# Quantising the normed tokens earlier, and one expert product and one root later, in a two-layer decoder

## What was changed

Five moves, all in the second half. (1) TensorE turns the normed tokens of group n at step p = 1 instead of 5, in bank `pd` instead of `pe_` where a group m exists; the waits that keep `pe_` free go to the product with the quantised weight. (2) The first key sums, which write `pd`, wait until the quantising has read it. (3) VectorE quantises behind the scaling of the second query block (`scale_q(m, 1)`) instead of behind the sum of the fourth, from `pd`. (4) The sixth expert product (`experts(5)`) goes from step 8 to step 9, behind the second key sums. (5) ScalarE's root for the third norm stands behind the copy of the key sums (`keep_sums`) instead of in the p loop. In a pass without m the quantising keeps its place and bank.

```diff
--- before.py
+++ after.py
@@ -696,12 +696,14 @@
 
                 def turn_xn():
                     pe.wait_ge(xn_ready.sem, xn_ready.at(n, 1))
+                    if m is not None:
+                        pe.wait_ge(yz_kept.sem, yz_kept.at(m, 0))
+                    turn(pd, nrm, xn_turned)
+
+                def quantised():
+                    pe.wait_ge(xq_ready.sem, xq_ready.at(n, 1))
                     bank_free(gap_ready, f)
                     bank_free(cn_kept, m)
-                    turn(pe_, nrm, xn_turned)
-
-                def quantised():
-                    pe.wait_ge(xq_ready.sem, xq_ready.at(n, 1))
                     pe.wait_ge(between.sem, 1)
                     for t in range(TILES):
                         last = pe.matmul(pe_[:, t * P:(t + 1) * P], tT[:, t * P:(t + 1) * P], wq[:, :],
@@ -810,6 +812,8 @@
 
                 def key_sums(c, part):
 
+                    if c == 0 and part == 0 and n is not None:
+                        pe.wait_ge(xq_ready.sem, xq_ready.at(n, 1))
                     if c == 1 and part == 0:
                         pe.wait_ge(yz_kept.sem, yz_kept.at(m, 4))
                     for squared in (yk_squared_p, yk_squared_v):
@@ -947,6 +951,8 @@
                             if p == 3:
                                 turn_q(1)
                                 queries(m, 2)
+                        if n is not None and m is not None and c == 0 and p == 1:
+                            turn_xn()
                         if f is not None and c == 0:
                             if p == 2:
                                 turn_x5()
@@ -960,8 +966,6 @@
                             if p == 7:
                                 turn_q(3)
                         if n is not None and c == 0:
-                            if p == 5 and m is not None:
-                                turn_xn()
                             if p == 6:
                                 quantised()
                         if n is not None and c == 1:
@@ -972,7 +976,7 @@
                         if f is not None and c == 1:
                             if p == 5:
                                 experts(4, p1t_ready)
-                            if p == 8:
+                            if p == 9:
                                 experts(5, z1_kept)
                         if m is not None and p == 9:
                             values_y(4 * c)
@@ -1378,8 +1382,6 @@
                             if p == 6:
                                 query_root(m, 3)
                                 keep_q(2)
-                        if n is not None and c == 0 and p == 8:
-                            root_n(x3_stat, x3_rstd)
                         if n is not None and c == 1:
                             if p == 3:
                                 keep(p1t, pe_[:, :], p1_turned, p1t_ready)
@@ -1387,6 +1389,8 @@
                                 keep(z1, pe_[:, :], z1_made, z1_kept, bias=w("bv1"))
                     if m is not None:
                         keep_sums(c)
+                    if n is not None and c == 0:
+                        root_n(x3_stat, x3_rstd)
                     if m is not None:
                         keep_v(4 * c)
                     if f is not None and c == 0:
@@ -1884,7 +1888,8 @@
                 def quantise():
 
                     dve.wait_ge(xn_turned.sem, xn_turned.at(n, 1))
-                    own(dve.tensor_scalar(tT[:, :], pe_[:, :], ffs[:, 4:5], QB - 1e-5, ALU.mult, ALU.min))
+                    bank = pe_ if m is None else pd
+                    own(dve.tensor_scalar(tT[:, :], bank[:, :], ffs[:, 4:5], QB - 1e-5, ALU.mult, ALU.min))
                     dve.tensor_scalar(tT[:, :], tT[:, :], -QB + 1e-5, None, ALU.max).then_inc(xq_ready.sem, 1)
 
                 def sum_x3():
@@ -2028,6 +2033,8 @@
                     query_sum(m, 1)
                     keep_q(0)
                     scale_q(m, 1)
+                    if n is not None:
+                        quantise()
                     keep_q(1)
                     query_sum(m, 2)
                 if f is not None:
@@ -2035,7 +2042,7 @@
                 if m is not None:
                     scale_q(m, 2)
                     query_sum(m, 3)
-                if n is not None:
+                if n is not None and m is None:
                     quantise()
                 if m is not None:
                     keep_q(2)
```

## What the kernel has to compute

```python
# x is what the first layer's cross attention and its norm leave
xn = (x - mu) * rsqrt(var + LN_EPS) * ln_gamma + ln_beta
w_q = clip(round(weight / (beta + EPS)), -1.0, 1.0)
gamma = max(abs(xn))                                  # over all tokens
xq = clip(xn * QB / gamma, -QB + EPS, QB - EPS)       # QB = 128
x = layernorm(x + (xq @ w_q) * (gamma * beta / QB))   # third norm: x3
...
# second layer's cross attention (queries from the context, 16 heads of 64)
qn = rmsnorm(q, qn_g) * scale
kn = rmsnorm(k, kn_g)                                 # k of tokens and context
attn = softmax(qn @ kn^T)
...
# mixture of experts
y = einsum('bsd,eod->bseo', inputs, We) + be
out = einsum('bseo,bse->bso', y, cw)
```

## Where the time went without the edit

| quantity | before |
|---|---|
| median of 3 runs | 2649.81 us (2649.77 to 2651.06) |
| the profiled execution's own time | 2655.46 us |
| span of the profile | 2653.7 us |
| PE (TensorE matmul) busy | 2443.6 us, 92% |
| DVE (VectorE) busy | 1840.2 us, 69% |
| ACT (ScalarE) busy | 1350.5 us, 51% |
| POOL (GpSimd) busy | 558.7 us, 21% |
| chain that ended last, by engine | PE 62%, DVE 30%, ACT 6%, issue 2% |
| granted TensorE clock, mean | 0.979 of full speed |

### Profiler output for the unedited kernel

The page is one execution under the profiler, slowest core; times in us unless marked ns, Lnnn a source line. Parts: engine busy times, 40 slices in busy tenths (PEclk is TensorE's granted clock), DMA queues, the critical chain, the costliest instruction groups (busy, mean ns, idle before and its releaser), DMA issues.

```text
span 2653.7 us, 74534 instructions
## 1 busy us (share of the span) xinstructions
PE 2443.6 (92%) x32626; PEld 1574.6 (59%) x32626; DVE 1840.2 (69%) x4237; ACT 1350.5 (51%) x2355; POOL 558.7 (21%) x504
## 2 busy tenths in 40 slices
PE   7999999999999975999999999999999999999997
PEld 4666666666666653565565565565565565565564
DVE  4877888887887874566676676676676676676655
ACT  3545555555555542655555555555555555555552
POOL 1232222222233232112112112112112012012010
PEclk9999999999999985999999999999999999999998
DMA  2000000000000000000000000000000000000000
GB/s 74 10 14 10 10 10 10 10 10 10 14 10 14 6 34 21 6 2 10 2 10 9 2 10 9 2 10 9 2 9 10 2 10 9 2 10 10 2 6 9
DMA packets 29267, 28.23 MB, mean 11 GB/s; under 512 B 1288, under 2 KB 26128, under 8 KB 28560
## 3 DMA queue, kind: packets, MB, share of 16 engines
q1 hardware_dynamic: 28944, 23.47, 2.9%
HBM read 19.27 MB, written 4.19 MB: 9 GB/s over the span
## 4 chain that ended last, share of the span: by engine, by line
PE 62%; DVE 30%; ACT 6%; issue 2%; POOL 0%; DMA 0%; SPq 0%; DVEq 0%; POOLq 0%; ACTq 0%
PE pa L835 6%; PE pb L870 5%; PE pa L889 4%; PE pc L808 4%; PE pe L930 4%; PE pc L855 3%; PE pd L881 3%; PE pd L499 3%; PE pa L432 3%; PE pc L436 2%; PE pb L525 2%; PE pc L471 2%; PE pa L450 2%; PE pc L788 2%; DVE small L1870 2%; DVE st L1937 2%
## 5 line engine op out<-in xcount | busy, mean ns | idle before, releaser
L1590 POOL TENSOR_TENSOR sq<-kt 128x512 f32<-128x512 f32 x128 | 133.2, 1040 | 682.8 <-ACT kt L1308 508.2
L835 PE MATMUL pa<-wts,vblk 128*128 128x512 f32 x512 | 245.8, 602 | 0.0
L1497 POOL TENSOR_TENSOR va<-va,small 128x1024 f32<-128x1024 f32 x64 | 121.7, 1902 | 576.4 <-DVE small L1675 576.4
L1955 DVE TENSOR_TENSOR st<-pc,small 128x1024 f32<-128x1024 f32 x128 | 155.7, 1217 | 83.6 <-PE pc L855 69.2
L1329 ACT ACTIVATE st<-st,small 128x1024 f32<-128x1024 f32 x128 | 146.7, 1146 | 117.6 <-DVE st L1955 117.6
L2010 DVE SCALAR_TENSOR_TENSOR y<-pe,small,y 128x128 f32<-128x128 f32 x420 | 147.2, 350 | 72.2 <-PE pe L930 59.4
L855 PEld LDWEIGHTS pc<-qt,kt 64*64 64x64 f32 x8192 | 131.1, 134 | 73.7 <-issue 46.5
L870 PE MATMUL pb<-va,st 128*64 128x65 f32 x4096 | 151.6, 225 | 11.8 <-DVE sq L1966 11.4
L835 PEld LDWEIGHTS pa<-wts,vblk 128*128 128x128 f32 x512 | 91.7, 190 | 118.8 <-issue 103.3
L1323 ACT ACTIVATE va<-pa 128x1024 f32<-128x1024 f32 x128 | 129.8, 1014 | 58.6 <-PE pa L835 58.6
L870 PEld LDWEIGHTS pb<-va,st 128*64 128x64 f32 x4096 | 134.2, 137 | 41.2 <-issue 18.9
(11 more groups left out here) (355 smaller groups left out, 5301.3 us busy)
## 6 DMA issues: line engine op xcount, KB each, us to landing
x_in<-x SPq DMA_DIRECT2D x16, 256.0 KB, 2.9
c_in<-ctx_t SPq DMA_DIRECT2D x16, 256.0 KB, 2.7
c_in<-ctx SPq DMA_DIRECT2D x16, 256.0 KB, 3.1
out<-zx SPq DMA_DIRECT2D x15, 256.0 KB, 2.4
wts<-weights_b SPq DMA_DIRECT2D x1, 2048.0 KB
wts<-weights_a SPq DMA_DIRECT2D x1, 1032.0 KB, 6.3
wts<-weights_a SPq DMA_DIRECT2D x1, 1024.0 KB, 9.4
wts<-weights_a SPq DMA_DIRECT2D x1, 961.0 KB
```

Source lines behind the costliest of these rows:

```text
L835: last = pe.matmul(pa[:, 512 * h:512 * h + 512], kvt[:, b, :], w("yv", 512 * h, 512 * h + 512), start=True, stop=True)
L1955: dve.tensor_tensor(st[:, b % 2, :].rearrange("p (e a n) -> p e a n", e=2, n=S), pc[:, :].rearrange("p (e a n) -> p e a n", e=2, n=S), by_ ...
```

## On the chip

Run time went down by 1.6%.

The changed kernel takes 2607.68 us (median of 4 runs, 2605.85 to 2610.12), the one before 2650.25 us (median of 4 runs). The ratio is 0.984, 95% interval 0.9823 to 0.9857: faster, by 42.6 us.

What follows compares the result with a forecast made beforehand. In the second half TensorE is nearly always busy, but the chain of waits was taken to run through VectorE; 30 us (15 passes) plus 12 us (14 passes) off 2649.8 gave 2608 us, range 2598 to 2628.

Steps and rivals of the forecast that it cites:

- The early place has room for the quantising: Behind the second query block's scaling: VectorE's 3.21 us of holes should fit about 2.02 us of quantising work.
- The slower case: Turned tokens reach VectorE only after its holes: 2.3 us a pass lost, 15 passes, about 2685 us; chance of slower 0.05.
- The quantising takes 2.0 us a pass off its old place: Between the fourth query block's sum and scaling: removing both instructions saves 2.0 us in each of 15 passes, 30 us.
- the fourth block's root or a copy on ScalarE: Possible next limit once the quantising leaves its old place; part of the gain may be lost there, no size given.
- The 1.27 us were taken for the instruction's own price: Old place, fourth block: 0.75 us and 1.27 us of quantising stand on the chain, counted as 2.0 us saved a pass.
- The root's move is no extra gain: ScalarE's copy of the sums goes at once, not behind a 1.98 us wait; no added gain, lets the 2.0 us survive.
- The expert product: Sixth expert product's 0.87 us wait is filled by key sums; the projection behind starts 0.87 us earlier, 14 passes, 12 us.
- The sum: Quantising's 30 us plus the expert product's 12 us: 42 us off 2649.8, so 2608 us.

## Afterwards

### Why the prediction came out right, and where its steps did not

The forecast was 2608 us and the kernel took 2607.68 us. The direction and two mechanisms were right, that the quantising fits in VectorE's holes and that the key sums fill the expert product's wait; of the three moves the first was priced too high and the second at nothing, and the two errors nearly cancelled. The measured cause of the 42.6 us: each of three moves (the quantising with its turn and bank, the root for the third norm, the sixth expert product) takes a wait or a piece of work off the chain of a pass, and the period, the time of one of the 14 full passes, falls from 99.18 to 96.12 us. The quantising moved alone gives 1.48 us, the root alone 0.74 us and the expert product alone 0.82 us; together 3.04 us, against 3.06 us with all of them.

- **The early place has room for the quantising: right.** It was said that VectorE has 3.21 us of holes behind the second query block's scaling for 2.02 us of work, and that TensorE's turn of the tokens falls into a wait of its own. In the changed kernel the normed tokens are turned by 1720.90 and taken at 1724.19, the copy behind them starts without idle time, and the following sum of squares waits 2.02 us as before. The work took less than forecast, 1.21 us from its start to its end, so the first hole of 1.19 us nearly sufficed; whether 2.02 us would have fitted was not tested. TensorE's next wait, for the second block's scaling, shrank from 1.60 to 1.27 us, and the turn behind it starts 8.33 us into the pass against 8.32 us before. The slower case, in which the tokens come late, did not arise.
- **The quantising takes 2.0 us a pass off its old place: wrong in size, 1.48 us.** The sum took both instructions' whole durations, 0.75 and 1.27 us, for the gain. What counts is where the next limit lies. VectorE now waits 0.38 us for TensorE's turn of the third query block, which became the limit: with four of its turns made twice (0.43 us of TensorE) the changed kernel took 2613.49 us in its one run and 0.43 us more a pass (96.12 to 96.55 us), while with the same turns the period of the kernel before stayed at 99.18 us. The rest of the difference is overlap between neighbouring instructions: the copy behind the quantising began 1.89 us after the sum of squares ended (1761.02 against 1759.13), not 2.02 us, and 1.89 - 0.38 = 1.51 us. The prediction had looked for the next limit at the fourth block's root or a copy on ScalarE; it was TensorE.
- **The 1.27 us were taken for the instruction's own price: wrong, 0.43 us are.** The second quantising instruction reads and writes 128x512 float32 values in SBUF. It took 0.43 us in the two first passes, in which no GpSimd instruction had started ahead of it, and 1.27 us in all 14 full passes, where GpSimd's square of a key block had started 0.05 to 0.06 us ahead of it (in one pass at 1759.77 against 1759.83) and ended at 1760.81; the instruction ended at 1761.10, 0.29 us behind it. With the square held back until the quantising was done, and nothing moved, it took 0.43 us and the kernel 2640.77 us instead of 2650.7 us, 0.82 us a pass. So 0.82 of the 1.48 us can be had by not meeting GpSimd, with nothing moved, and the new place adds the remaining 0.66 us. In the pass with groups m and n alone VectorE came first (1073.50 against GpSimd's 1073.85) and was not held up: the quantising's move alone made the stretch of the first two passes just 0.65 us shorter (139.70 to 139.05 us).

  The Trainium skill ("SBUF — State Buffer", section "Who interferes with whom") states that VectorE, in its two-port modes, and GpSimd share one pair of SBUF ports under an exclusive lock, that whoever issues first has it for the whole instruction, and that `tensor_scalar` can enter such a mode while the other fully blocks. By that rule the trace agrees: the end at 1761.10, just behind GpSimd's 1760.81, is a wait for the whole square and not a halved rate; at half its rate the instruction of 0.43 us would have been done by about 1760.69 (an estimate, twice 0.43 us behind its start), before the square was. What mode the instruction ran in no run here shows.
- **The root's move is no extra gain: wrong, 0.74 us a pass.** The prediction saw that ScalarE's copy of the key sums stood behind the root's 1.98 us wait, but priced the move at nothing: it was only to let TensorE's turn of the sums keep up, so that the quantising's gain would survive. The gain survived without it, 1.48 us a pass with the root in its old place. And TensorE had waited for that copy all along: before, 3.17 us passed from the sum for the third norm to its turn of the key sums, after, 2.48 us. The first scores, the bias product and the next values all come behind that turn on TensorE. In the kernel before, the chain that ended last ran from that sum through its statistics on VectorE and ScalarE's root and copy to the turn; in the changed kernel it stays on TensorE there. The root moved alone took the kernel from 2650.7 us (median of 11 runs of the kernel before, beside 2650.25 us of the 4 above) to 2643.48 us.
- **The expert product: right, 0.87 us forecast, 0.82 us measured.** The product had waited for ScalarE's copy of the attended values, and the second key sums now fill that time; the product moved alone took the kernel from 2650.7 to 2639.76 us. What the forecast left out is the last pass, which has no such copy: there the key sums wait 1.01 us for GpSimd's square with the expert product behind them (measured with the expert product moved alone), and the pass is 0.86 us longer. That is 0.03% of the time.
- **The sum.** Forecast 15 x 2.0 + 14 x 0.87 = 42 us. Measured, by parts in the full passes: 14 x (1.48 + 0.74 + 0.82) = 42.6 us, the two passes ahead of them 1.2 us, the last one -0.86 us. A term 0.52 us a pass too large met a term 0.74 us too small; that they nearly cancelled is luck, and a forecast that close is not evidence for each of its terms.

### What to carry to other kernels

Price a removed instruction by the time from which the one behind it would otherwise have started, not by its own duration: look for what lies ready then on the other engines, and expect the gain to stop there. When an instruction moves out of a queue of waits, follow each engine that waits for the queue and not only the one that is longest; the root's move paid on TensorE, not on VectorE. And compare an instruction's duration across all its occurrences before using it: 0.43 us in two passes and 1.27 us in fourteen was in the trace from the start, and pointed at a contention that a single extra wait could remove.

### What the runs showed of the hardware

A VectorE `tensor_scalar` from SBUF to SBUF (128x512, float32) takes 0.43 us alone and 1.27 us when a GpSimd `tensor_tensor` on SBUF (1.04 us) starts 0.05 to 0.06 us ahead of it. The profile counts the added time as busy time of the instruction, so it shows as no idle time and under no releaser; VectorE's busy total was 11.4 us lower in the kernel with the square held back (1828.8 against 1840.2 us) with its work unchanged. GpSimd's own instruction keeps its 1.04 us.

The changed kernel has a second place that looks the same. The four `tensor_scalar` instructions that normalise `x5`, the result of the second cross attention (SBUF to SBUF, 128x128 each), take 2.11 to 2.12 us together in 15 groups, where GpSimd's sum `xbx` has started 0.75 us ahead of them, and 1.11 to 1.12 us in the last group, where GpSimd does nothing; both kernels show this:

```profile
1718.29 1.27 POOL L1573 TENSOR_TENSOR xbx<-kq,wts 128x512 f32<-128x512 f32 x1
...
1719.04 2.11 DVE L1883 TENSOR_SCALAR x_in<-resx,small 128x128 f32<-128x128 f32 x4
...
2575.98 1.11 DVE L2151 TENSOR_SCALAR x_in<-resx,small 128x128 f32<-128x128 f32 x4 [0.60 <-ACT small L1449]
```

They stand on the chain that ended last. That the added 1.0 us is the same contention, and what ending it would give, no run here tests.
